# Two attention and expert layers in one kernel: presets moved to GpSimd, spreads to one queue, a shorter warm-up, routing moved by a tile

**Profiler page.** One profiled execution on the slowest core, in us unless ns is written; L12 is line 12 of the kernel. 1 busy time (PEld: TensorE's weight loads), 2 busy tenths in 40 slices (PEclk: granted clock), 3 DMA queues, 4 the chain that ended last, 5 costly groups with the idle time before them and its releaser, 6 DMA issues.

```text
span 497.6 us, 8846 instructions
## 1 busy us (share of the span) xinstructions
PE 481.7 (97%) x3308; PEld 363.7 (73%) x3308; DVE 255.0 (51%) x756; ACT 195.0 (39%) x411; POOL 97.0 (19%) x154
## 2 busy tenths in 40 slices
PE   7899999999999999999999999999999999999994
PEld 6555655478999987564554455657999999999994
DVE  4688886855474655956679365403322222322210
ACT  4626565534456533536466633101222222212221
POOL 2568400022023000200000000650112212122122
PEclk9999999999999999989999999999999999999999
DMA  8740049992232200660000210573898776676712
GB/s 270 219 133 2 2 151 371 374 335 85 64 107 86 76 22 21 200 213 1 2 1 0 72 57 1 177 238 122 275 343 247 196 258 199 220 246 187 253 21 30
DMA packets 43896, 73.14 MB, mean 147 GB/s; under 512 B 3553, under 2 KB 34241, under 8 KB 43844
## 3 DMA queue, kind: packets, MB, share of 16 engines
q1 hardware_dynamic: 34436, 59.68, 36.5%
q0 software_dynamic: 4336, 6.75, 5.9%
q10 hardware_dynamic: 5072, 6.04, 3.7%
HBM read 56.35 MB, written 14.51 MB: 142 GB/s over the span
## 4 chain that ended last, share of the span: by engine, by line
PE 81%; DVE 11%; DMA 3%; issue 2%; POOL 2%; ACT 1%; SPq 0%; ACTq 0%; POOLq 0%; DVEq 0%
PE PS L2066 18%; PE PS L2083 9%; PE PS L938 8%; PE PS L1974 8%; PE PS L948 6%; PE PS L1847 6%; PE PS L1860 6%; PE PS L1985 4%; DVE W L1147 4%; PE PS L969 4%; PE PS L408 3%; PE PS L382 2%; PE PS L957 1%; PE PS L393 1%; DMA X<-in_x 1%
## 5 line engine op out<-in xcount | busy, mean ns | idle before, releaser
L1147 DVE TENSOR_REDUCE W<-PS 128x2 f32<-128x512 f32 x128 | 83.4, 686 | 33.3 <-PE PS L938 32.7
L2066 PE MATMUL PS<-PR,W 128*128 128x128 f32 x836 | 96.6, 275 | 0.0
L2066 PEld LDWEIGHTS PS<-PR,W 128*128 128x128 f32 x836 | 95.1, 192 | 0.1
L938 PE MATMUL PS<-W 32*128 32x256 f32 x512 | 81.8, 403 | 2.8 <-DVE W L1147 1.6
L948 PE MATMUL PS<-W 32*128 32x512 f32 x256 | 77.6, 645 | 0.2
L938 PEld LDWEIGHTS PS<-W 32*128 32x128 f32 x512 | 54.5, 186 | 25.3 <-issue 12.9
L2881 POOL DMA_INDIRECT out<-PR,slots x19 | 29.6, 1558 | 133.0 <-ACT PR L2828 115.3
L2083 PE MATMUL PS<-W,PR 128*128 x228 | 52.4, 379 | 0.0
L1298 ACT ACTIVATE PR<-PS 128x512 f32<-128x512 f32 x64 | 35.0, 595 | 33.1 <-PE PS L948 32.8
L2083 PEld LDWEIGHTS PS<-W,PR 128*128 128x128 f32 x228 | 41.9, 190 | 4.9
L2105 DVE TENSOR_TENSOR PR<-PR,PS 128x512 f32<-128x512 f32 x19 | 13.1, 688 | 58.8 <-PE PS L2066 58.8
(11 more groups left out here) (285 smaller groups left out, 605.6 us busy)
## 6 DMA issues: line engine op xcount, KB each, us to landing
W<-in_rguT SPq DMA_DIRECT2D x19, 1408.0 KB, 6.2
W<-in_L_ffn_W SPq DMA_DIRECT2D x16, 512.0 KB, 10.1
W<-in_rdT SPq DMA_DIRECT2D x5, 768.0 KB, 9.3
scratch_rows<-W SPq DMA_DIRECT2D x1, 2860.0 KB
VR<-scratch_rows SPq DMA_DIRECT2D x19, 130.0 KB
scratch_x<-W SPq DMA_DIRECT2D x1, 2048.0 KB, 14.0
PR<-scratch_x SPq DMA_DIRECT2D x16, 128.0 KB, 2.1
scratch_y<-PR SPq DMA_DIRECT2D x16, 128.0 KB
```

The lines of the kernel that those rows point to most:

```text
L938: m = pe.matmul(PS[:, bank, q * FK:(q + 1) * FK], QT[r:r + 32, g, c:c + 128], KT[r:r + 32, g, b * FK:(b + 1) * FK], start=True, stop=True)
L1147: dve.tensor_reduce(NM[:, s % 2, q:q + 2, c], PS[:, m_bank(use), :].rearrange("p (q n) -> p q n", q=2), AX, ALU.max).then_inc(sem("m_free" ...
L2066: m = pe.matmul(PS[:, bank, j * 128:(j + 1) * 128], W[:, o:o + 128], XS[:, r % 2, k, :], start=(k == 0), stop=(k == 1))
```

**Timings so far.**

| what | before |
| --- | --- |
| time, median of 3 runs | 498.82 us (496.45 to 499.92) |
| the profiled execution | 498.82 us, its span 497.6 us |
| TensorE busy | 481.7 us, 97% of the span |
| VectorE busy | 255.0 us, 51% |
| ScalarE busy | 195.0 us, 39% |
| GpSimd busy | 97.0 us, 19% |
| granted TensorE clock, mean | 0.995 |

**Task.**

```python
# layer 0, as the kernel stages it
x  = x + attention(layernorm(x), ctx, mask0) @ Wo + bo     # 16 heads
y  = expert[argmax(logits(x))](layernorm(x))               # 8 experts, 256 -> 512 -> 256, gelu
x  = x + gate * y
# layer 1
x  = x + attention(norm(x @ Wq), norm(ctx @ Wk), norm(ctx @ Wv), mask1)
x  = x + shared(layernorm(x)) + sum(gate_e * expert_e(layernorm(x)))   # 1 shared, top 2 of 7 routed, silu
```

**Change tried.** It has five parts. (1) The presets of `QT` for the second batch go from ScalarE to GpSimd, which does them before its chain of deviations; the other presets read a tile of zeros (`NM`) instead of one broadcast value. (2) The two spreads that ScalarE issued are issued by SyncE. (3) The warm-up is 24 matmuls instead of 34, and of the two later groups of 6 one is gone. (4) In the first expert stage the second half's strips, logits, ranks and places are each put at another place between the tiles, and the statistics and the first normal rows of layer 1 come in one piece at tile 11. (5) SyncE issues the store of tile i-1 before the load of tile i+3.

```diff
--- before.py
+++ after.py
@@ -242,7 +242,7 @@
 
 
     STEPS = 8
-    WARM = 34
+    WARM = 24
 
     def bank_uses():
         six, seven = [], []
@@ -604,7 +604,7 @@
 
     def compact(kind, f):
 
-        return sem("compact"), ((3, 4), (6, 8), (11, 12))[kind][f]
+        return sem("compact"), ((3, 4), (6, 8), (9, 10))[kind][f]
 
     def spread(q, dst, kind, r, f=None):
 
@@ -623,12 +623,14 @@
             spread(sp, KT, 0, r).then_inc(sem("kt"), 16)
         sp.wait_ge(*compact(1, 0))
         spread(sp, QT[:, :, 0:512], 1, 0, 0).then_inc(sem("kt"), 16)
+        spread(sp, QT[:, :, 0:512], 1, 1, 0).then_inc(sem("qt"), 16)
         sp.wait_ge(sem("counted"), 1)
         sp.dma_start(KT[ROW_MASK:128:32, :, :].rearrange("p g (b n) -> p (g b) n", n=FK),
                      mval0[0:4, :].unsqueeze(1).to_broadcast([4, NG * NB, FK])).then_inc(sem("masked"), 16)
         small_loads()
         sp.wait_ge(*compact(1, 1))
-        spread(sp, QT[:, :, 0:512], 1, 0, 1).then_inc(sem("qt"), 16)
+        for r in range(2):
+            spread(sp, QT[:, :, 0:512], 1, r, 1).then_inc(sem("qt"), 16)
         late_small_loads()
         sp.dma_start(m1i, A["mask1"].rearrange("b (q p) n -> p (b q) n", p=128)).then_inc(sem("m1"), 16)
         load_proj(0, 3)
@@ -667,6 +669,10 @@
         pool.memset(BSZ, 0.0).then_inc(c, 1)
         pool.wait_ge(c, CONSTS - 1)
         pool.memset(iota_j[:, 0:1], -1.0).then_inc(c, 1)
+        pool.wait_ge(sem("col"), 16)
+        pool.wait_ge(c, CONSTS - 2)
+        for j in range(2):
+            pool.tensor_scalar(QT[:, 2 * j:2 * j + 2, 512:1024], zero_rows(), cols[:, C_MASK, 0:1], None, ALU.add)
         deviations_pool(pool_own, "x0_1", 4)
         pool.wait_ge(sem("counted"), 2)
         keys_alike(pool_own, mc[0], mt[0], 0).then_inc(sem("counted"), 1)
@@ -714,26 +720,22 @@
         preset(QT[:, 0:2, 0:512], C_MASK)
         act.wait_ge(sem("col_bias"), 1)
         queries_compact(0, 0)
-        act.wait_ge(*compact(1, 0))
-        spread(act, QT[:, :, 0:512], 1, 1, 0).then_inc(sem("qt"), 16)
         preset(QT[:, 2:4, 0:512], C_MASK)
         queries_compact(1, 1)
-        act.wait_ge(*compact(1, 1))
-        spread(act, QT[:, :, 0:512], 1, 1, 1).then_inc(sem("qt"), 16)
         act.wait_ge(sem("stats"), NORMS[True]["x0_1"])
         for i in (2, 3):
             normal_act("x0_1", i, XN[:, 4 + i, :], X[:, 4 + i, :]).then_inc(sem("xn"), 1)
-        preset(QT[:, 0:2, 512:1024], C_MASK)
         act.wait_ge(*at(0, "turned", 3))
         act.activation(XT[:, 0, 512:1024], PS[:, 3, :], ACT.Copy).then_inc(sem("xt"), 1)
-        preset(QT[:, 2:4, 512:1024], C_MASK)
         for f in range(2):
             queries_compact(2 + f, 3 + f)
 
+    def zero_rows():
+        return NM[:, :, :, :].rearrange("p i q n -> p (i q n)").rearrange("p (g n) -> p g n", g=2)
+
     def preset(dst, constant):
 
-        zeros = iota_e[:, 0:1].unsqueeze(2).to_broadcast([128, 2, 512])
-        act.activation(dst, zeros, ACT.Identity, bias=cols[:, constant, 0:1]).then_inc(sem("compact"), 1)
+        act.activation(dst, zero_rows(), ACT.Identity, bias=cols[:, constant, 0:1]).then_inc(sem("compact"), 1)
 
     def keys_compact(f):
 
@@ -796,10 +798,9 @@
                 m = keys_half(f, b)
                 if b:
                     m.then_inc(sem("k_ps"), 1)
-        warm(6)
         pe.wait_ge(*at(0, "wp_1", 16))
         values_of(0)
-        warm(6)
+        warm(WARM // 4)
         pe.wait_ge(sem("consts"), CONSTS)
         pe.wait_ge(*at(0, "xn", 4))
         for k in range(2):
@@ -1190,7 +1191,6 @@
             dve.wait_ge(*got(t))
             settle(v, dve.scalar_tensor_tensor(X[:, t, :], OB[:, 0, t, :], gw[:, 0, t:t + 1], X[:, t, :], ALU.mult, ALU.add))
             dve.bn_stats(ST[:, COLUMN["x1_0"] + t, :], X[:, t, :]).then_inc(*v.up())
-        yield
         yield from deviations(v, "x1_0")
 
     def queries_begun(v):
@@ -1939,10 +1939,10 @@
         for i in range(first, first + 3):
             load_x(i)
         for i in tiles:
+            if i > first:
+                store_y(i - 1)
             if i + 3 <= last:
                 load_x(i + 3)
-            if i > first:
-                store_y(i - 1)
         store_y(last)
 
     MAIN, ALL = range(TILES0), range(4 * TILES0)
@@ -2187,8 +2187,9 @@
 
         def mid(i):
             if i == 3:
-                pe.wait_ge(sem("lg"), 2)
-                logits_turned(5).then_inc(sem("logits_ps"), 1)
+                taken(6, "rows0_1")
+                taken(7, "rows0_1")
+                logits_strips(0, 4, 5).then_inc(sem("logits_ps"), 1)
             elif i == 13:
                 pe.wait_ge(*at(1, "wp_2", 16))
                 project_batch("q1_0", "x1_0", 2, 0)
@@ -2200,10 +2201,11 @@
 
         def first_maxima(i, part):
 
-            if (i, part) == (3, "up"):
-                taken(6, "rows0_1")
-                taken(7, "rows0_1")
-                logits_strips(0, 4, 5).then_inc(sem("logits_ps"), 1)
+            if (i, part) == (2, "down"):
+                pe.wait_ge(sem("lg"), 2)
+                logits_turned(5).then_inc(sem("logits_ps"), 1)
+            elif (i, part) == (4, "up"):
+                ranks_pe(1).then_inc(sem("ranks"), 1)
             elif (i, part) == (13, "up"):
                 pe.wait_ge(sem("x1_rows"), 4)
                 turn_batch("x1_0", rows_for(0, 0))
@@ -2225,8 +2227,6 @@
             if i == 2:
                 pe.wait_ge(*at(0, "rows", 8))
                 turn_batch("rows0_1", rows_for(0, 1))
-            elif i == 3:
-                ranks_pe(1).then_inc(sem("ranks"), 1)
             elif 7 <= i < 11:
                 if i == 7:
                     pe.wait_ge(sem("nk_rows"), 4)
@@ -2355,7 +2355,6 @@
         dve_xt("close1", 1)
         whole(gates0(v, 0))
         second_rows = statistics(v, "rows0_1", rows_of(1))
-        x1_begun = combined_statistics(v)
         add_projected("project1", 1, 0)
 
         def beside(i):
@@ -2374,6 +2373,7 @@
                 dve.wait_ge(sem("logits_ps"), 3)
                 settle(v, logits_of_strips(0, 4, 5))
                 whole(choose_experts(v, 1))
+            elif i == 4:
                 dve.wait_ge(sem("ranks"), 2)
                 whole(places0(v, 1, (sem("ranked"), 2)))
             elif i == 5:
@@ -2398,11 +2398,10 @@
                     mask_keys(n)
             elif i == 11:
                 dve.wait_ge(sem("kept"), 16)
-                next(x1_begun)
-            elif i == 12:
-                whole(x1_begun)
+                whole(combined_statistics(v))
                 for j in range(2):
                     normal_dve("x1_0", j, OB[:, 0, j, :], X[:, j, :]).then_inc(sem("x1_rows"), 1)
+            elif i == 12:
                 dve_xt("x1_0", 0)
             elif i == 13:
                 raw = [half(6 + j // 2, j) for j in range(4)]
```

**Estimate beforehand.** The prediction took TensorE, busy 97% of the span, to bound the kernel. Its terms, -0.3 for the expert stage, +0.3 for VectorE beside GpSimd and +0.4 for the mask rows' DMA, summed to +0.4 us: 499.2 us, range 496.2 to 501.5.

**Outcome.** Run time went up by 0.67%.

| what | before | after |
| --- | --- | --- |
| time, median of 16 runs each | 498.59 us (496.45 to 501.71) | 501.86 us (499.28 to 504.48) |
| ratio | | 1.0067, 95% interval 1.0042 to 1.0093 |
| the profiled execution, its span | 498.82, 497.6 us | 502.15, 500.8 us |
| first scores of TensorE start | 21.14 us | 22.21 us |
| bias matmul of the first expert tile | 124.52 us | 127.19 us |

The change made the kernel slower, by 3.27 us of 498.59. Executions more than 1.5% above the fastest of their kernel are left out of the medians and of what is computed from them. The page after has the same busy share of TensorE, and the windows of the first expert stage show what the earlier trace rows did not have. The columns are the window, its length, the busy time of PE, PEld, DVE, ACT and POOL with instruction counts, the granted clock, the DMA share and GB/s.

The account below looks back on a forecast made before the run.

Parts of the forecast that it names:

- The load is issued later, but three tiles ahead of its use.: First expert stage: the store issued ahead of the next tile's load costs TensorE no wait; within the stage's 0 to -0.3 us.
- the term of 0 to -0.3 us for the stage: First expert stage: moved routing, statistics in one piece and store ahead of load together change the time by 0 to -0.3 us.
- Running the combined statistics in one piece rearranges work that TensorE does not wait for.: First expert stage: statistics in one piece cause TensorE no wait; counted within the stage's 0 to -0.3 us.
- GpSimd has the time for two presets, and VectorE loses up to 0.3 us beside them.: Kernel start: two presets fit GpSimd's 11.93 us idle time; VectorE's normalization of the first rows loses up to +0.3 us.
- The mask rows' DMA behind one more spread costs 0.4 us.: First 25 us, SyncE's queue: the mask rows' DMA goes out later, shifting all that follows by an estimated 0.4 us, less slack.
- The clock holds; if not, the key matmuls take 4 us a group and all starts 4 us late.: Kernel start, shorter warm-up: clock stays 1.00; otherwise key matmuls take 4.0 us a group, not 1.99, and the kernel 504 us.
- The 504 us that the prediction gave for that case: Whole kernel, if the clock falls after the shorter warm-up: chain about 4 us late plus the other delays, ending at 504 us.
- TensorE has almost nothing to give in the expert stage, so edits there are worth 0 to -0.3 us.: First expert stage: TensorE busy 44.78 of 45.00 and 39.95 of 40.00 us, so edits there bring 0 to -0.3 us.

**Why the prediction was wrong.**

The prediction was 499.2 us with a range of 496.2 to 501.5 and 86% for within 1%. The time was 501.86 us against 498.59, a ratio of 1.0067 (1.0042 to 1.0093): within 1%, but slower beyond noise and above the range. The main cause is the first expert stage, from the first to the last tile's bias matmul: it took 72.86 us instead of 70.58, which is 2.28 us of the 3.3. In these two traces 1.55 us of it come from issuing each tile's load behind the previous tile's store, and 0.68 us from the statistics in one piece. The rest is VectorE held up beside GpSimd at the start, 1.0 us.

- *"The load is issued later, but three tiles ahead of its use."* This step failed, and with it the term of 0 to -0.3 us for the stage. Three tiles is how the buffers are numbered, not when the load is issued. The store waits for ScalarE's copy of a finished tile; behind it, the load of tile 9 was issued 3.85 us ahead of its use instead of 6.3, and that of tile 8 2.7 us instead of 3.4, while a load was seen to take 4.0 us. In the stage TensorE waited 0.8 us for the loads of tiles 8 and 10. With the load alone put first again the stage fell from 72.86 to 71.31 us and the median from 501.86 to 499.08 us; 1.0 us of that, to within 0.5, is left when executions with the same mean granted clock are compared, called equal clock below. Two more traces with the load behind the store, of the changed kernel with the presets on ScalarE and with the long warm-up, put the loss at 1.31 and 0.77 us. The store put first in the kernel before, alone, cost the stage 0.48 us: the moved routing had already brought the load of tile 8 closer to its use, to 2.3 us with the load first, and for that tile the two moves add up.
- *"Running the combined statistics in one piece rearranges work that TensorE does not wait for."* Failed too. All of layer 1's first statistics and the normalization now stand in VectorE's program ahead of its copy of the next tile's rows, and TensorE waited 0.5 us for that copy. With the load first, the presets on ScalarE and the statistics back in two pieces the stage fell by another 0.68 us, 71.31 to 70.63, against 70.58 in the kernel before; the gap between tiles 11 and 12 was 9.13 or 9.14 us in all four traces with one piece and 8.45 or 8.46 in all four with two. A busy share of 51% for VectorE hid that at this tile its queue was full.
- *GpSimd has the time for two presets, and VectorE loses up to 0.3 us beside them.* The time was there, 5.87 us in an idle stretch of 11.93, but the loss was mis-sized. It was looked for in the normalization, which kept its 0.73 us; it fell on the small operations ahead of it, 0.16 us to 0.97 and 0.17 to 0.72. The chain lost 1.36 us, began 0.34 us earlier and so ended 1.02 us later, and the first scores came at 22.21 us instead of 21.14. With the presets on ScalarE again they came at 20.92, 1.29 us earlier. The Trainium skill, in "SBUF — State Buffer", section "Who interferes with whom", says that VectorE and GpSimd share one pair of ports; a VectorE instruction with two SBUF inputs contends for it with a GpSimd instruction that reads SBUF, and in VectorE's 2-port modes the one that issues second fully blocks until the first is done. The trace agrees that they hinder each other, and not with a block for the whole instruction: six tensor_tensor with two inputs in SBUF ran at their usual 0.16 us inside GpSimd's two operations of 2.9 us each, and no operation took longer than 1.02 us.
- *The mask rows' DMA behind one more spread costs 0.4 us.* It cost 0.05 us in the changed kernel: TensorE's wait for it went from 1.12 to 1.17 us. The term was not wrong in kind: with the long warm-up, the load first, the presets on ScalarE and the statistics in two pieces, the two spreads of the first queries took 1.78 us to issue, the wait was 1.92 us and the first scores came at 21.63 us. With the short warm-up and the rest the same, the spreads took 1.13 us and the first scores came 0.75 us earlier.
- *The clock holds; if not, the key matmuls take 4 us a group and all starts 4 us late.* Half right. The 16 key matmuls took 6.26 us in one piece instead of twice 1.99 with a gap, so they did run slowly, but they were not the last to arrive: TensorE still waited 0.63 us for the normalized rows. With the long warm-up put back they ended 1.57 us earlier, and the first scores stayed at 22.25 us. At equal clock that kernel is as slow as the changed one, to within 0.5 us. In another kernel with the short warm-up they took 1.99 us a group. The Trainium skill's "TensorE: Matmul & The Clock Gate", section "What's actually happening", has the point of the transition varying between runs by half a microsecond. These traces have it vary by more: the 16 matmuls took 6.26, 5.72 and 5.32 us in three kernels with the short warm-up and twice 1.99 in a fourth. The 504 us that the prediction gave for that case are also 0.5 us more than its own terms give, 498.8 plus 4.0, 0.3 and 0.4.
- *TensorE has almost nothing to give in the expert stage, so edits there are worth 0 to -0.3 us.* The first half holds, the conclusion does not. A stage without idle time can gain nothing, but it can lose on every new wait, and three edits touched what feeds it.

What stays open: with the load, the presets and the statistics undone, the ratio was 1.0038 (0.9998 to 1.0077) and the kernel 0.8 us behind the kernel before at equal clock, though its first scores and its stage show no loss; with the long warm-up as well it was 0.9999 (0.9956 to 1.0042) and 0.0 us. In the changed kernel the long warm-up gave nothing back at equal clock. The mean granted clock was 0.9917 over 69 executions with the short warm-up and 0.9929 over 78 with the long one, which is within the scatter. So a cost of the shorter warm-up of up to 1.3 us is not settled. How the 1.0 us that the load's place is worth in the runs divides between the order and the moved routing beside it was not settled either.

**What to carry to other kernels.**

An engine that is busy all the time makes a stage safe from gains, not from losses: for each edit beside it, take from the timeline how long before its use a transfer is issued and how long the transfer takes, tile by tile, since the nominal depth of the buffers says neither. Where a load and a store share an issuing queue, put the one that something waits for ahead of the one that itself waits for a late result. Work moved to an idle engine is priced by the engine whose chain runs beside it, small operations included, and not only by whether the idle time is long enough.

**What the runs showed of the hardware.**

- VectorE's small operations (128x4) beside GpSimd's 128x1024 tensor_scalar: most keep their 0.16 us, single ones take 0.56 to 1.02, at the same places in the trace with the load put first (0.97) and with the long warm-up (0.97), and nowhere in the traces in which GpSimd does nothing there. The 128x256 normalization kept 0.73 us.
- GpSimd needed 2.9 us for a 128x1024 tensor_scalar from SBUF to SBUF, where ScalarE needed 1.15.
- Short stretches at the lower clock come at another place in each execution (28 us in one profile, 200 to 220 in another) and differ in number: runs of the changed kernel with a mean granted clock of 0.998 and 0.999 took 499.88 and 499.28 us, those with 0.985 and 0.986 took 504.25 and 504.39. Profiles are compared stage by stage for that reason, and not by their ends.
- The issue of two DMAs by SyncE that took 1.13 us in one profile took 1.78 in another with the same code at that place, and what waited behind them came 0.75 us later.
